# A graph-attention layer on eight cores: the last head in two row halves, another check of the fail flag, and one block in place of two

### What is the reference?

```python
h = jnp.einsum('ni,hif->hnf', x, W)            # x 6144x512, 8 heads of 64
s1 = jnp.einsum('hnf,hf->hn', h, a1)
s2 = jnp.einsum('hnf,hf->hn', h, a2)
scores = leaky_relu(s1[:, :, None] + s2[:, None, :], negative_slope=0.2)
scores = jnp.where(adj[None] > 0, scores, -9e15)   # adj 6144x6144 of 0 and 1
att = jax.nn.softmax(scores, axis=-1)
out = jnp.einsum('hnm,hmf->hnf', att, h)
out = jnp.transpose(out, (1, 0, 2)).reshape(6144, 512)
return layernorm(x + elu(out), axis=-1)        # eps 1e-5, no scale or shift
```

### What does the change do?

The 48 matmuls of each of the last four steps are put in another order: row half 0 of all four steps first, then row half 1. The division, ELU, statistics, power and output rows of the tail are done by row half, with the heads in three groups (0 to 4, 5 and 6, and 7), and one of six output tiles moves from VectorE to ScalarE. `y` lies over `near` instead of `neg`. Most of the check moves ahead of the second half's last statistics; the sum over the partitions is a matmul of a column of fails with a column of ones into a free PSUM bank, and only partition 0 of `flag` is written. There is one block for both paths: every engine waits for the flag's semaphore, loads the flag and branches, with a hint for the branch placed ahead of the tail, the slow path lies in bodies of its own behind a meeting of the engines, and SyncE waits for the stores at the very end. The diff below leaves out declarations and the other engines' copies of the same branch.

```diff
@@ -70,13 +70,23 @@
 
     keep = ExitStack()
     with keep:
+        block = keep.enter_context(nc.Block(no_gpsimd_drain=True))
         ident = keep.enter_context(nc.sbuf_tensor("ident", [P, P], f32))
         wa = keep.enter_context(nc.sbuf_tensor("wa", [P, KT, 2 * H], f32))
         flag = keep.enter_context(nc.sbuf_tensor("flag", [P, 1], i32))
+        flag_ready = keep.enter_context(nc.semaphore("flag_ready"))
+        y_stored = keep.enter_context(nc.semaphore("y_stored"))
+        redo_here = keep.enter_context(nc.semaphore("redo_here"))
+        ENGINES = 5
+
+        def meet(engine):
+
+            engine.drain().then_inc(redo_here, 1)
+            engine.wait_ge(redo_here, ENGINES)
 
         with ExitStack() as ph:
             def sem(name):
-                return ph.enter_context(nc.semaphore(name))
+                return keep.enter_context(nc.semaphore(name))
...
@@ -147,7 +157,7 @@
 
             places = flat.rearrange("p (m h f) -> p m h f", h=H, f=F1)
             att, z, ey = (places[:, :, i, 0:F].rearrange("p (j h) f -> p j h f", j=J) for i in range(3))
-            y = neg[:].rearrange("p r t n -> p (r t n)").bitcast(f32)[:, 0:J * D].rearrange("p (j c) -> p j c", j=J)
+            y = near[:].rearrange("p m n -> p (m n)").bitcast(f32)[:, 0:J * D].rearrange("p (j c) -> p j c", j=J)
...
@@ -158,6 +168,8 @@
             def acc_bank(h, half, side):
 
                 return (ACC_BANKS * h + 2 * half + side) % 8
+
+            FAIL_BANK = acc_bank(H - 2, 0, 0)
...
+            half_summed, last_joined, last_den, last_rden = sem("half_summed"), sem("last_joined"), sem("last_den"), sem("last_rden")
+            last_att, last_min, last_exp, last_pos, last_z = sem("last_att"), sem("last_min"), sem("last_exp"), sem("last_pos"), sem("last_z")
+
             ROW_HALVES = (range(0, J // 2), range(J // 2, J))
-
-            TAIL = (slice(0, H - 1), slice(H - 1, H))
+            AT = tuple(slice(tiles[0], tiles[-1] + 1) for tiles in ROW_HALVES)
+            LAST = STEPS - RING
+            hints = {}
+            EARLY, LATE = slice(0, H - 3), slice(H - 3, H - 1)
+            ACT_Y = (ROW_HALVES[0][1:], ROW_HALVES[1][2:])
...
-                for half, tiles in enumerate(ROW_HALVES):
-                    sp.wait_ge(y_ready, (half + 1) * (len(tiles) - 1))
-                    sp.wait_ge(y_ready_act, half + 1)
-                    at = slice(tiles[0], tiles[-1] + 1)
+                hints["sp"] = sp.mark_branch_hint_location()
+                for half, at in enumerate(AT):
+                    sp.wait_ge(y_ready, (1, 3)[half])
+                    sp.wait_ge(y_ready_act, (2, 3)[half])
                     sp.dma_start(row_tiles(out)[:, at], y[:, at]).then_inc(y_stored, 16)
-                sp.wait_ge(y_stored, 32)
...
                 take_att(H - 2)
-                for half, tiles in enumerate(ROW_HALVES):
-                    at = slice(tiles[0], tiles[-1] + 1)
+                hints["pool"] = pool.mark_branch_hint_location()
+                for half, at in enumerate(AT):
                     pool.wait_ge(eps_added, half + 1)
                     nc.gpsimd.tensor_tensor(rstd[:, at], spread[:, at], minus_half[:, at], ALU.pow).then_inc(pow_ready, 1)
-                pool.wait_ge(fail_ready, 1)
-                nc.gpsimd.partition_all_reduce(fail_all[:], fail[:], P, RMAX).then_inc(fail_max, 1)
 
...
@@ -437,12 +452,26 @@
                         act.wait_ge(masks_used, UPS * (u - XS + 1))
                     nc.scalar.mul(vp[:, slot_of(u), :, 0:F1], unit_big(u), 1.0 / LOW).then_inc(vp_high, 1)
 
-                def take_exp(part):
-
-                    act.wait_ge(att_ready, TAIL[part].stop)
-                    nc.scalar.activation(ey[:, :, TAIL[part], :], att[:, :, TAIL[part], :], ACT.Relu, scale=-1.0).then_inc(min_ready, 1)
-                    act.wait_ge(min_ready, part + 1)
-                    nc.scalar.activation(ey[:, :, TAIL[part], :], ey[:, :, TAIL[part], :], ACT.Exp, scale=-1.0).then_inc(exp_ready, 1)
+                def take_exp(half, heads):
+
+                    done = 2 * half + (heads == LATE) + 1
+                    act.wait_ge(att_ready, heads.stop)
+                    nc.scalar.activation(ey[:, AT[half], heads, :], att[:, AT[half], heads, :], ACT.Relu, scale=-1.0).then_inc(min_ready, 1)
+                    act.wait_ge(min_ready, done)
+                    nc.scalar.activation(ey[:, AT[half], heads, :], ey[:, AT[half], heads, :], ACT.Exp, scale=-1.0).then_inc(exp_ready, 1)
+
+                def last_take_exp(half):
+                    act.wait_ge(last_att, half + 1)
+                    nc.scalar.activation(ey[:, AT[half], H - 1, :], att[:, AT[half], H - 1, :], ACT.Relu, scale=-1.0).then_inc(last_min, 1)
+                    act.wait_ge(last_min, half + 1)
+                    nc.scalar.activation(ey[:, AT[half], H - 1, :], ey[:, AT[half], H - 1, :], ACT.Exp, scale=-1.0).then_inc(last_exp, 1)
+
+                def last_y(half):
+
+                    act.wait_ge(shift_ready, half + 1)
+                    for j in ACT_Y[half]:
+                        nc.scalar.activation(y[:, j, :].rearrange("p (h f) -> p h f", f=F), z[:, j], ACT.Identity,
+                                             bias=shift[:, j:j + 1], scale=rstd[:, j:j + 1]).then_inc(y_ready_act, 1)
 
                 for k in range(KT):
                     act.wait_ge(w_loaded[k], 16)
...
@@ -488,14 +517,14 @@
                     if s + SIGNS < STEPS:
                         signs(s + SIGNS)
                     h, g = divmod(s, GROUPS)
-                take_exp(0)
-                take_exp(1)
-                for half, tiles in enumerate(ROW_HALVES):
-
-                    j = tiles[-1]
-                    act.wait_ge(shift_ready, half + 1)
-                    nc.scalar.activation(y[:, j, :].rearrange("p (h f) -> p h f", f=F), z[:, j], ACT.Identity,
-                                         bias=shift[:, j:j + 1], scale=rstd[:, j:j + 1]).then_inc(y_ready_act, 1)
+                hints["act"] = act.mark_branch_hint_location()
+                for half in range(2):
+                    take_exp(half, EARLY)
+                    take_exp(half, LATE)
+                last_take_exp(0)
+                last_y(0)
+                last_take_exp(1)
+                last_y(1)
 
             @block.vector
             def _(dve):
...
@@ -645,29 +679,96 @@
                     dve.wait_ge(total_ready, h + 1)
                     nc.vector.tensor_copy(dens[:, h, :], total[:, h % 2, :, F]).then_inc(checked, 1)
 
-                def add_pos(part, j):
-
-                    if j == 0:
-                        dve.wait_ge(att_ready, TAIL[part].stop)
+                def parts_of(half, heads):
+
+                    return [(j, heads) for j in ROW_HALVES[half]] if heads == EARLY else [(AT[half], h) for h in range(heads.start, heads.stop)]
+
+                def add_pos(half, heads):
+
+                    if half == 0:
+                        dve.wait_ge(att_ready, heads.stop)
                         dve.wait_ge(own_loaded, 16 * J)
-                    last = nc.vector.scalar_tensor_tensor(out=z[:, j, TAIL[part], :], in0=att[:, j, TAIL[part], :], scalar=0.0,
-                                                          in1=z[:, j, TAIL[part], :], op0=ALU.max, op1=ALU.add)
-                    if j == J - 1:
-                        last.then_inc(pos_added, 1)
-
-                def add_exp(part):
-
-                    dve.wait_ge(pos_added, part + 1)
-                    dve.wait_ge(exp_ready, part + 1)
-                    for j in range(J):
-                        last = nc.vector.scalar_tensor_tensor(out=z[:, j, TAIL[part], :], in0=ey[:, j, TAIL[part], :], scalar=-1.0,
-                                                              in1=z[:, j, TAIL[part], :], op0=ALU.add, op1=ALU.add)
-                    last.then_inc(z_ready, 1)
-
-                def take_stats(part, j):
-                    if j == 0:
-                        dve.wait_ge(z_ready, part + 1)
-                    nc.vector.bn_stats(stats[:, j, part, :], z[:, j, TAIL[part], :])
+                    for at in parts_of(half, heads):
+                        last = nc.vector.scalar_tensor_tensor(out=z[:, at[0], at[1], :], in0=att[:, at[0], at[1], :], scalar=0.0,
+                                                              in1=z[:, at[0], at[1], :], op0=ALU.max, op1=ALU.add)
+                    last.then_inc(early_pos if heads == EARLY else late_pos, 1)
+
+                def add_exp(half, heads):
+
+                    dve.wait_ge(early_pos if heads == EARLY else late_pos, half + 1)
+                    dve.wait_ge(exp_ready, 2 * half + (heads == LATE) + 1)
+                    for at in parts_of(half, heads):
+                        last = nc.vector.scalar_tensor_tensor(out=z[:, at[0], at[1], :], in0=ey[:, at[0], at[1], :], scalar=-1.0,
+                                                              in1=z[:, at[0], at[1], :], op0=ALU.add, op1=ALU.add)
```

(236 more changed lines are left out.)

22 lines of the change are left out of this document (14 added, 8 removed).

### What did one profiled run look like?

How to read it: one execution, slowest core, us unless ns; L and a number is a source line. 1 busy time by engine, 2 the same in 40 slices (tenths; PEclk the granted TensorE clock), 3 DMA queues, 4 the chain that set the end, 5 groups by cost and what they waited for, 6 DMA issues and landing times. The chain is left out here.

```text
span 449.9 us, 13421 instructions; the slowest of 8 cores (446.2 to 449.9 us)
## 1 busy us (share of the span) xinstructions
PE 405.7 (90%) x5569; PEld 330.2 (73%) x5569; DVE 415.8 (92%) x716; ACT 346.8 (77%) x513; POOL 26.6 (6%) x33
## 2 busy tenths in 40 slices
PE   3879999999999979999999999999999999999800
PEld 0334444444444579999999999999999999999800
DVE  3789999899997999999999999999999999999890
ACT  4134554668876569999999999999999999999320
POOL 0000000000000000020020020020020020030010
PEclk9989999999999999999999999999999999999965
DMA  7777899988995452311281211211211212000003
GB/s 178 221 234 234 277 297 311 301 275 293 303 311 166 156 118 40 60 27 25 62 166 27 60 27 26 62 25 27 62 26 25 62 25 51 3 1 4 1 5 143
DMA packets 47972, 53.07 MB, mean 118 GB/s; under 512 B 33008, under 2 KB 33056, under 8 KB 47904
## 3 DMA queue, kind: packets, MB, share of 16 engines
q1 hardware_dynamic: 47904, 52.13, 40.4%
HBM read 44.14 MB, written 7.99 MB: 116 GB/s over the span
## 5 line engine op out<-in xcount | busy, mean ns | idle before, releaser
L427 ACT ACTIVATE sign<-s_b,s2p 128x768 int8<-128x768 f32 x294 | 250.5, 929 | 5.3 <-DVE pos L576 5.2
L907 PE MATMUL psum<-ring,pos 128*128 128x130 f16 x2304 | 163.6, 220 | 7.2 <-DVE neg L589 3.8
L907 PE MATMUL psum<-vn,neg 128*128 128x130 f16 x2304 | 162.5, 220 | 0.0
L907 PEld LDWEIGHTS psum<-ring,pos 128*128 128x128 fp8e4 x2304 | 139.7, 97 | 9.5 <-issue 8.7
L861 PE MATMUL psum<-w_hl,ring 128*128 128x512 f16 x576 | 136.0, 388 | 11.2 <-DVE ring L506 9.7
L907 PEld LDWEIGHTS psum<-vn,neg 128*128 128x128 fp8e4 x2304 | 138.8, 98 | 0.0
L861 PEld LDWEIGHTS psum<-w_hl,ring 128*128 128x128 f16 x576 | 53.8, 99 | 73.5 <-ACT ring L389 9.6
L576 DVE SCALAR_TENSOR_TENSOR pos<-sign,near 128x768 uint32<-128x768 uint32 x96 | 91.4, 952 | 0.7 <-ACT sign L427 0.7
L409 ACT ACTIVATE vn<-big 128x520 f16<-128x520 f32 x48 | 31.1, 648 | 40.6 <-DVE big L539 40.5
L557 DVE TENSOR_SCALAR sign<-s_b,s2p 128x768 uint8<-128x768 f32 x90 | 55.7, 619 | 0.0
L589 DVE TENSOR_SCALAR neg<-pos 128x1536 uint32<-128x1536 uint32 x46 | 43.8, 953 | 0.1
(11 more groups left out here) (69 smaller groups left out, 163.9 us busy)
## 6 DMA issues: line engine op xcount, KB each, us to landing
vn<-in_x_c SPq DMA_DIRECT2D x24, 512.0 KB, 6.8
work<-in_adj_t SPq DMA_DIRECT2D x20, 384.0 KB, 6.3
adj_more<-in_adj_t SPq DMA_DIRECT2D x18, 384.0 KB, 6.9
weighed_rows<-big SPq DMA_DIRECT2D x24, 260.0 KB, 6.0
big<-weighed_rows SPq DMA_DIRECT2D x24, 260.0 KB, 3.9
s_b<-in_adj_t SPq DMA_DIRECT2D x10, 384.0 KB, 6.9
s_b<-s_rows SPq DMA_DIRECT2D x8, 384.0 KB, 4.1
vn<-in_x_own SPq DMA_DIRECT2D x6, 256.0 KB, 5.4
```

The source lines that it names most:

```text
L427: last = nc.scalar.activation(sign[:, s % SIGNS, t, :], s1_b[:, h % 2, :], ACT.Sign, bias=s2p[:, 0, g * G + t, h:h + 1])
L907: last = nc.tensor.matmul(acc_of(h, j, side), mask[:, s % RING, t, j * P:(j + 1) * P].bitcast(f8), values, start=first and j == rows[0], s ...
```

### How fast was the old version?

| | |
|---|---|
| time, median of 3 | 453.73 us (453.3 to 454.44) |
| profiled execution, its own time | 453.12 us |
| its span, slowest core (all: 446.2 to 449.9) | 449.9 us |
| PE busy | 405.7 us (90%) |
| DVE busy | 415.8 us (92%) |
| ACT busy | 346.8 us (77%) |
| POOL busy | 26.6 us (6%) |
| granted TensorE clock, mean by core | 0.965 to 0.974 |

### What was expected?

The prediction took VectorE, then a serial chain of checks, barriers and the branch, to bound the kernel's end. Store landed at 443.1 plus 1.5 us closing gave 444.6, 5.3 us under 449.9; forecast 448.4 us, range 446.4 to 451.2.

### What happened to the run time?

The edit saved 1.1% of the run time.

The changed kernel takes 449.25 us (median of 4, 448.81 to 449.46) against 454.09 us (median of 4, 453.3 to 455.78) before: the ratio is 0.9887, with a 95% interval of 0.9857 to 0.9917. The direction was forecast, and the time lies 0.85 us above the 448.4 predicted, inside the range.

The account below looks back on a forecast made before the run.

Parts of the forecast that it names:

- the gain behind the last rows: After the last output rows: flag, block end, load and branch shorten, so the span ends at 444.6 instead of 449.9.
- The prediction's sum: Kernel end: flag near 440.2, branch beside the last store, store landed at 443.1, closing 1.5 us, end at 444.6.
- Row order on TensorE returns at most 1.81 us: Tail: VectorE is kept idle only 1.81 us by TensorE, so reordering rows there can return no more.
- The last output rows come a little later than before: End of VectorE's tail: last rows at 438.8 to 439.3, against 438.43 before.
- VectorE's own work: VectorE's tail: 19.0 us of work loses one output tile (0.5), gains split small operations and the check's first part (about 1.2).
- 1.5 us of waits that cannot be covered any more: VectorE's tail, second half: waits for ScalarE and for the power (0.99) can no longer be covered, about 1.5 us.
- The closing costs 1.5 us behind the store: Kernel end: closing the one block after the second store lands at 443.1 takes perhaps 1.5 us, ending at 444.6.
- the branch to run beside the store: After the flag, near 440.2: the branch runs while the last store is still moving, landing at 443.1.
- strongest way to no gain: Jump over the slow path: some engine fetches late despite the hint, later rows delay the store; branch costs 5.6 us, time 453.
- 5.3 us on the span: Whole span: its end moves from 449.9 to 444.6, which is 5.3 us less.

### Why was the prediction right, and which steps of it were off?

Stages are counted here from the end of VectorE's last mask, its last instruction of the main loop, as medians of the eight cores unless a core is named; what the device's time has beyond the slowest core's span is called the time outside the span.

**The main cause.** The change gains 4.8 us because the serial chain behind the last output rows is shorter. The fail flag is written 0.5 us behind VectorE's last check instead of 4.5 (slowest core; 4.1 in the median), and no engine waits any more for a block end, which stood behind the second store, before it loads the flag and branches: together 3.5 us of the span (28.0 us instead of 31.5 behind the last mask). Some 1.2 us more come from outside the span, where the branch hints work. With only these parts of the change made (flag by matmul, one block with hints) and the old tail kept, the kernel took 448.19 us, ratio 0.9897 (0.9867 to 0.9928); the full change has 0.9887 (0.9857 to 0.9917). The prediction put the gain behind the last rows, and there most of it was.

**The two parts need each other.** With the flag by matmul alone the ratio was 0.9999 (0.9982 to 1.0017), although the flag came 3.6 us sooner: the first block's end still waited for the second store, which SyncE saw landed at 444.7 while VectorE had been through at 441.6. With one block and hints alone it was 0.9953 (0.9938 to 0.9969), because the flag still came from GpSimd's reduction. Two waits of nearly the same end stood side by side (store landed at 25.9 us, flag at 26.2), so a cure for the flag alone uncovers the store. The prediction's sum dealt with both at once and was right to.

**Row order on TensorE returns at most 1.81 us: held, and other work used it up.** The idle time in front of the first PSUM read is gone, but VectorE is busy 20.25 us between its last mask and its last rows instead of 18.56, with 68 instructions instead of 60.

**The last output rows come a little later than before: direction right, size too small.** The prediction had them at 438.8 to 439.3, which is 0.4 to 0.9 us later; measured from the last mask they are 1.45 us later (22.2 against 20.75 us). The term that was mis-sized is VectorE's own work: 0.7 us net in the prediction, 1.7 in fact. Its 1.5 us of waits that cannot be covered any more was about right: VectorE is idle 1.98 us in that stretch, against 0.40 us before beside the wait for TensorE. The second store now lands 3.7 us after its issue instead of 4.9, as the first has landed before it is issued, and is in memory 25.9 us behind the last mask on the profiled core, 25.7 before. With the old tail and one block it is there 25.4 us behind the last mask, for reasons not known; so the new tail puts the store 0.5 us later. While ScalarE sets the end at 28.0 us that costs nothing.

**The closing costs 1.5 us behind the store: this step failed.** No row stood behind that term. It took 2.5 us (store seen landed at 444.9, end at 447.4), because the prediction took the branch to run beside the store on every engine. Loading the flag took 1.1 us instead of 0.5, and ScalarE then stood still for 3.5 us behind its branch, as long as without any hint (3.7 us with all hints taken out). The prediction had named this stall as its strongest way to no gain, but only as all or nothing; it came on one engine of the four whose jump is far. With ScalarE's hint put 39 recorded instructions earlier, ahead of that engine's last regular instruction fetch, the stall was 0.5 us, the end came 26.3 us behind the last mask instead of 28.0, and the kernel took 445.5 us, ratio 0.9833 (0.9806 to 0.986). With the hint put later instead it took 448.18 us, ratio 0.9885, as with no move.

**The time outside the span: left out of the sum.** The prediction counted 5.3 us on the span and took them off the time. The stage behind the last mask gave 3.5 us, and another 1.4 us came from outside the span, where the profiled execution had 3.2 us before and 1.8 after (in the median of all runs 3.0 and 1.8). With the hints taken out of the changed kernel it was 3.6 to 4.4 us again and the kernel took 450.54 us, ratio 0.9942 (0.9919 to 0.9964), which leaves about half of the gain. So the number 448.4 was close by luck: a gain in the span that was put too high stood against a gain outside it that was not seen. The DMA queues show fetches of code at and behind the last instruction: four within 0.6 us of the end in the kernel before, five in the changed kernel without hints, the last of them 1.0 us behind the end, and one behind the end in the changed kernel. That they are what takes the time is argued only: with ScalarE's hint early no fetch starts behind the end on any core, and the time outside the span is 1.8 us all the same.

The Trainium skill, page "Runtime: NRT & Kernel Launch", section "Instruction fetch mechanics", says that an engine's instructions stream in sequentially and that a taken branch to a target outside the two blocks at hand has to fetch it by DMA before the engine goes on. The traces agree: 3.4 to 4.3 us for each jump over the slow path on four engines before, and 0.5 us on GpSimd, whose slow path is some fifteen instructions. The same section of the Trainium skill gives the blocks as 16 KiB; the profile of the changed kernel shows that size on the queue that by its count of fetches is TensorE's (0.74 MB in 45) and half of it on the other engines' queue (0.16 MB in 20), and the measurement decides.

### What carries over to other kernels?

Look at what comes behind the last useful instruction as its own stage: a check, a flag, a block end, a load and a jump over code that never runs took 11.5 us behind the last rows here (438.4 to 449.9), 6.5 of them behind the landing of the second store (443.4). Where two waits end close together, a cure for one shows nothing, so take both away before you judge either. And check in the trace of each engine that its branch hint did something: the time from the branch to the next instruction is 0.5 us if it did and about 3.5 if it didn't. An engine whose next instruction waits for something else, as SyncE for the store here, does not show it.

### What did the runs show of the hardware?

- A branch over far code costs 2.6 to 4.4 us on SyncE, ScalarE, VectorE and TensorE; with a hint that works, 0.4 to 0.6 us.
- ScalarE's hint worked 57 us ahead of the branch (hint at 384.3, branch at 441.5) and did nothing 30 us or 12 us ahead of it. By counting instructions between fetches, ScalarE's last regular fetch lies at some 407 us, ahead of both places that failed. VectorE's and TensorE's hints worked only 25 and 22 us ahead of their branches (hints at 418.1 and 420.9, branches at 443.2), each with a regular fetch of its engine in between (430.8 and 423.9), so the distance in time alone does not decide it. Between the early hint and the branch the four engines' queue carries two fetches, as many as at the same places of the changed kernel, so the hint seems to turn the next regular fetch to the branch's target instead of adding one. SyncE's hint does not fit that neatly: a fetch follows it 2.3 us later (380.0 and 382.2), though SyncE's next regular fetch comes only at 432.7 when the hints are out. How hints work stays open, and that their place matters is shown.
- GpSimd's reduction of one column over the partitions took 3.8 to 5.9 us from the last check to the flag over the cores of the kernel before and of that with one block alone, a matmul with a column of ones and a copy 0.5 us.
- Loading the flag in five engines took 1.0 to 1.2 us each while the store was moving and 0.5 us in the kernel before, when the store had landed; with one block and GpSimd's late flag it was 0.5 us too. That the store slows it down is likely by this, but was not tried by itself.
